# Post-norm decoder on eight cores: GpSimd's wide operations in pieces, samples innermost, value biases folded, a new order

**Profile.** One profiled execution on the slowest core, in us unless ns is written; L12 is line 12 of the kernel. 1 busy time (PEld: TensorE's weight loads), 2 busy tenths in 40 slices (PEclk: granted clock), 3 DMA queues, 4 the chain that ended last, 5 costly groups with the idle time before them and its releaser, 6 DMA issues.

```text
span 361.9 us, 13410 instructions; the slowest of 8 cores (355.9 to 362.4 us)
## 1 busy us (share of the span) xinstructions
PE 299.0 (83%) x5239; PEld 234.6 (65%) x5239; DVE 295.6 (82%) x837; ACT 230.7 (64%) x590; POOL 184.6 (51%) x345
## 2 busy tenths in 40 slices
PE   2987999997988983887888879988998997988592
PEld 2675665776877761776767868967785775654340
DVE  2553459888889899969857899999999998999995
ACT  2253567768887645586768859868987574645221
POOL 2692028472457295324708273685376362766353
PEclk9998999999998795599969999999999998969956
DMA  5134300002010010100101200000000000000000
GB/s 152 59 114 158 113 5 2 2 12 66 16 48 4 2 47 12 34 5 11 39 3 45 48 2 4 3 2 3 2 2 2 4 0 2 10 1 9 7 15 22
DMA packets 11094, 9.78 MB, mean 27 GB/s; under 512 B 1145, under 2 KB 10441, under 8 KB 10906
## 3 DMA queue, kind: packets, MB, share of 16 engines
q1 hardware_dynamic: 11034, 8.94, 8.7%
HBM read 5.29 MB, written 0.52 MB: 16 GB/s over the span
## 4 chain that ended last, share of the span: by engine, by line
DVE 44%; PE 34%; issue 11%; ACT 4%; DMA 4%; SPq 2%; POOL 0%; POOLq 0%; DVEq 0%; ACTq 0%
PE banks L989 6%; PE banks L743 5%; DVE slab L1518 4%; DVE stat L1455 3%; PE banks L974 3%; PE banks L859 3%; DMA arena<-arena 2%; PE banks L886 2%; DVE slab L1427 2%; DVE hbuf L1465 2%; DVE rmax L1432 2%; PE banks L869 2%; SPq L655 2%; PE banks L756 2%; DVE mix L1565 2%
## 5 line engine op out<-in xcount | busy, mean ns | idle before, releaser
L1242 ACT ACTIVATE arena<-banks 128x512 bf16<-128x512 f32 x80 | 44.9, 616 | 7.7 <-PE banks L974 4.3
L1751 POOL TENSOR_SCALAR rstd<-mv 128x1 f32<-128x1 f32 x56 | 12.4, 222 | 69.3 <-DVE mv L1456 67.4
L989 PE MATMUL banks<-arena 128*64 128x64 bf16 x1920 | 40.8, 202 | 6.7 <-issue 4.9
L989 PEld LDWEIGHTS banks<-arena 128*64 128x64 bf16 x1920 | 37.2, 117 | 11.0 <-issue 9.1
L1189 ACT ACTIVATE x<-hbuf,mv,rstd 128x128 f32<-128x128 f32 x48 | 23.9, 498 | 21.0 <-POOL mv L1756 20.8
L1762 POOL TENSOR_TENSOR slab<-slab,rmax 128x1024 f32<-128x1024 f32 x16 | 30.4, 1903 | 10.8 <-DVE rmax L1432 10.8
L1752 POOL TENSOR_TENSOR rstd<-rstd,mhalf 128x1 f32<-128x1 f32 x56 | 31.6, 565 | 4.7
L1248 ACT COPY slab<-banks 128x320 f32<-128x320 f32 x64 | 26.5, 434 | 10.8 <-PE banks L989 10.0
L1772 POOL TENSOR_TENSOR arena<-slab,hbuf 128x640 f32<-128x640 f32 x16 | 24.2, 1534 | 14.1 <-ACT slab L1248 13.0
L974 PE MATMUL banks<-arena,spread 81*128 81x128 f16 x320 | 27.7, 227 | 4.2 <-DVE slab L1414 1.5
L1185 ACT COPY slab<-banks 128x512 f32<-128x512 f32 x40 | 22.9, 588 | 11.1 <-PE banks L869 10.9
(11 more groups left out here) (237 smaller groups left out, 799.3 us busy)
## 6 DMA issues: line engine op xcount, KB each, us to landing
arena<-arena SPq DMA_DIRECT2D x16, 96.0 KB
arena<-arena SPq DMA_DIRECT2D x16, 94.5 KB
pack<-in_pack SPq DMA_DIRECT2D x1, 1378.0 KB, 7.3
pack<-in_pack SPq DMA_DIRECT2D x1, 969.0 KB, 6.1
pack<-in_pack SPq DMA_DIRECT2D x1, 568.5 KB, 7.0
x<-in_x SPq DMA_DIRECT2D x1, 512.0 KB, 5.4
slab<-in_ctx SPq DMA_DIRECT2D x1, 512.0 KB, 6.8
out<-x SPq DMA_DIRECT2D x8, 64.0 KB, 1.5
```

Of the source, the lines that this page charges most:

```text
L989: mm = pe.matmul(ps[b * S:(b + 1) * S, k * 64:(k + 1) * 64], onehot[t][:, n % 4 * NK + k, b * S:(b + 1) * S], rhs, start=(part == 0), stop ...
L1242: act.activation(onehot[t][:, at:at + 4, :].rearrange("p n q -> p (n q)"), ps, ACT.Relu).then_inc(did[f"g0_hot{u}"], 1)
```

**Starting point.**

| | before |
|---|---|
| median of 3 runs | 367.3 us (364.35 to 376.8) |
| profiled execution | 364.62 us; spans of the cores 355.9 to 362.4 us |
| granted TensorE clock, by core | 0.918 to 0.935 |
| PE busy (page) | 299.0 us, 83% |
| DVE busy | 295.6 us, 82%, 837 instructions |
| ACT busy | 230.7 us, 64%, 590 instructions |
| POOL busy | 184.6 us, 51%, 345 instructions |
| chain that ended last | DVE 44%, PE 34%, issue 11%, ACT 4%, DMA 4% |
| POOL subtraction of maxima, L1762 | 16 of 1903 ns |
| POOL products with sampled keys, L1772 | 16 of 1534 ns |
| POOL weighing of samples, L1777 | 8 of 2407 ns |

**Computes.**

```python
# a0 (16 heads of 8); a2 has the same form, with keys and values from ctx
v = heads(hidden_states @ Wv + bv)
probs = jax.nn.softmax(scores, axis=-1)
ctx = jnp.einsum('bhqk,bhkd->bhqd', probs, v)
h = ctx @ Wo + bo + hidden_states

# g0: five samples per query and head, between two neighbours each
w0 = (1.0 - dx)[..., None]
w1 = dx[..., None]
sk = 0.5 * (w0 * _gather_pad0(Kh, i0) + w1 * _gather_pad0(Kh, i1))
sv = 0.5 * (w0 * _gather_pad0(Vh, i0) + w1 * _gather_pad0(Vh, i1))
scores = jnp.einsum('bhqd,bhqkd->bhqk', Qh / math.sqrt(HD), sk)
attn = jax.nn.softmax(scores, axis=-1)
ctx = jnp.einsum('bhqk,bhqkd->bhqd', attn, sv)
```

**Modification.** The bias of the values is no longer added to them. Since the probabilities of a row sum to one, bv @ Wo is added once to the output bias (steps w_bx, w_bv, w_bvc, w_bo, w_boc: two small matmuls for a0 and two for a2, with their bias laid out by channel), and ACT copies the values of a0, a1 and a2 alike. POOL's subtraction of maxima is made in four pieces of 256 columns, the two products with keys in two pieces each (four of 320), the weighing in four pieces of 320 columns, which writes with the ten weighed samples side by side; DVE's sum then reads them side by side. The hat weights carry the factor 0.5 from the start, so that the doubling before the reciprocal goes and the exponential's scale changes. The small steps w_* of an engine share one semaphore. COST, LEAD and DEFER are replaced, and with them the order of nearly all steps on all engines.

```diff
-    steps += [(f"{l}_v", PE, v_needs, f"M {l}_v"), (f"{l}_vc", ACTE if wide else DVE, [f"{l}_v"]),
+    steps += [(f"{l}_v", PE, v_needs, f"M {l}_v"), (f"{l}_vc", ACTE, [f"{l}_v"]),
...
+    for n in range(2):
+        put("w_bx", n, POOL, [("w_half", 0)])
+        put("w_bv", n, PE, [("w_bx", n)], "M w_bv")
+        put("w_bvc", n, ACTE, [("w_bv", n)])
+        put("w_bo", n, PE, [("w_bvc", n)], "M w_bo")
+        put("w_boc", n, DVE, [("w_bo", n)])
...
-        steps[("a0_xb", t)][2].extend(halves)
+        steps[("a0_xb", t)][2].extend(halves + [("w_boc", 0)])
+        steps[("a2_xb", t)][2].append(("w_boc", 1))
+        if t >= TILES // 2:
+            steps[("g0_samc0", t)][2].extend(("w_bo", n) for n in range(2))
...
-LEAD = 3211
+LEAD = 5648
...
+def signal_of(engine, name):
+
+    return f"weights_by_{engine}" if name.startswith("w_") else name
...
+        def quarters(n):
+            return [slice(i * n // 4, (i + 1) * n // 4) for i in range(4)]
...
+                def values_bias(n):
+
+                    pe.wait_ge(*done("w_bx", n))
+                    pe.wait_ge(*emptied("w_bv", n))
+                    ps, full = slot("w_bv", n), filled("w_bv", n)[0]
+                    pe.matmul(ps[:, 0:1], bias_by_channel[n], half2[:, 0:1], start=True, stop=True).then_inc(full, 1)
+
+                def output_bias(n):
...
+                    pe.matmul(ps[:, 0:D], bias_columns[n], W[("a0_wo", "a2_wo")[n]], start=True, stop=True).then_inc(full, 1)
...
-                def values_wide(t):
+                def values(l, t):
+                    heads, d = heads_of[l]
                     act.wait_ge(*done("w_zero", 0))
-                    act.wait_ge(*filled("a1_v", t))
-                    ps = slot("a1_v", t)
+                    act.wait_ge(*filled(f"{l}_v", t))
+                    ps = slot(f"{l}_v", t)
                     for p, r in on_partition_halves():
-                        src = ps[r, 0:4 * S].rearrange("p (b n d) -> p b n d", b=2, d=D32)
-                        ins = act.copy(v32[t][r, :, :, p, 0:D32], src)
-                    ins.then_inc(did["a1_vc"], 1)
+                        src = ps[r, 0:heads * d].rearrange("p (b n d) -> p b n d", b=2, d=d)
+                        ins = act.copy(v_of[l][t][r, :, :, p, 0:d], src)
+                    ins.then_inc(did[f"{l}_vc"], 1)
...
-                    act.activation(hat[t], dist[t].rearrange("p e (n h) -> p n e h", h=2), ACT.Relu, scale=-1.0,
-                                   bias=1.0).then_inc(did["g0_hat"], 1)
+                    act.activation(hat[t], dist[t].rearrange("p e (n h) -> p n e h", h=2), ACT.Relu, scale=-0.5,
+                                   bias=phalf[:, :]).then_inc(did["g0_hat"], 1)
...
-                def values(l, t):
-                    heads, d = heads_of[l]
-                    dve.wait_ge(*done("w_zero", 0))
-                    dve.wait_ge(*filled(f"{l}_v", t))
-                    ps = slot(f"{l}_v", t)
-                    weights(dve, pack_of[l])
-                    v, n = v_of[l][t], heads // 2
-                    for p, r in on_partition_halves():
-                        src = ps[r, 0:2 * n * d].rearrange("p (b n d) -> p b n d", b=2, n=n)
-                        bias = spread(W[f"bc_{l}_bv"][r, :].rearrange("p (n d) -> p n d", n=n), 1, 2)
-                        ins = dve.tensor_tensor(v[r, :, :, p, 0:d], src, bias, ALU.add)
-                    ins.then_inc(did[f"{l}_vc"], 1)
+                def output_bias(n):
+                    dve.wait_ge(*filled("w_bo", n))
+                    total = W[("bc_a0_bo", "bc_a2_bo")[n]]
+                    dve.tensor_tensor(total, total, slot("w_bo", n)[:, 0:D], ALU.add).then_inc(did["w_boc"], 1)
...
-                    link(dve.tensor_scalar(rmax[t], rmax[t], 2.0, None, ALU.mult))
...
-                                      bigp[t].rearrange("p (n k w) -> p n w k", n=HP, k=2 * NK), AX,
+                                      bigp[t].rearrange("p (n w k) -> p n w k", n=HP, k=2 * NK), AX,
                                       ALU.add).then_inc(did["g0_sum"], 1)
...
-                    pool.tensor_tensor(by_head, by_head, spread(rmax[t], 2, S), ALU.subtract).then_inc(did[f"{l}_sub"], 1)
+                    for at in quarters(H16):
+                        ins = pool.tensor_tensor(by_head[:, at], by_head[:, at], spread(rmax[t][:, at], 2, S), ALU.subtract)
+                    ins.then_inc(did[f"{l}_sub"], 1)
...
                     for h in range(2):
-                        kin = samp[t].rearrange("p (n k h) w -> p n k h w", n=HP, h=2)[:, :, :, h, 0:D8]
-                        q4 = spread(q_tok[t].rearrange("p (n h d) -> p n h d", n=HP, h=2)[:, :, h, :], 2, 2 * NK)
-                        dst = bigp[t].rearrange("p (n k h d) -> p n k h d", n=HP, h=2, d=D8)[:, :, :, h, :]
-                        ins = pool.tensor_tensor(dst, kin, q4, ALU.mult)
+                        for n in (slice(0, HP // 2), slice(HP // 2, HP)):
+                            ins = pool.tensor_tensor(dst[:, n, :, h, :], kin[:, n, :, h, 0:D8],
+                                                     spread(by_query[:, n, h, :], 2, 2 * NK), ALU.mult)
...
                     pool.wait_ge(*done("g0_weights", t))
-                    pool.tensor_tensor(bigp[t].rearrange("p (n d) -> p n d", d=D8), samp[t][:, :, D8:2 * D8], spread(wts[t], 2, D8),
-                                       ALU.mult).then_inc(did["g0_weigh"], 1)
+                    vin, dst, weight = (samp[t].rearrange("p (n k h) w -> p n k h w", n=HP, h=2),
+                                        bigp[t].rearrange("p (n h d k) -> p n k h d", n=HP, h=2, d=D8),
+                                        wts[t].rearrange("p (n k h) -> p n k h", n=HP, h=2))
+                    for h in range(2):
+                        for n in (slice(0, HP // 2), slice(HP // 2, HP)):
+                            ins = pool.tensor_tensor(dst[:, n, :, h, :], vin[:, n, :, h, D8:2 * D8],
+                                                     spread(weight[:, n, :, h], 3, D8), ALU.mult)
+                    ins.then_inc(did["g0_weigh"], 1)
```

More of the change, by code:

```diff
@@ L242 @@
            "f0_o": "f0_add", "f1_xT": "f1_xTc", "f1_gs": "f1_score", "f1_y": "f1_mix", "f1_gT": "f1_gTc", "f1_o": "f1_add",
-           "w_down": "w_downc", "w_up": "w_upc"}
+           "w_bv": "w_bvc", "w_bo": "w_boc", "w_down": "w_downc", "w_up": "w_upc"}
 READ_BY.update({f"g0_eq{n}": f"g0_hot{n}" for n in range(10)} | {f"g0_sam{n}": f"g0_samc{n}" for n in range(HP)})
@@ L252 @@
 COST = {
-    "p_xT": (880, 1061), "p_qk": (962, 1125), "p_sq": (842, 1064), "p_bias": (303, 505), "p_sk": (1744, 1956),
-    "r": (1913, 2039), "rt": (993, 1065), "a0_s": (960, 1040), "w_lenT": (214, 283), "a0_v": (324, 452),
-    "w_qT": (258, 328), "a0_pT1": (437, 600), "a0_pT0": (489, 600), "w_cnT": (135, 205), "w_off": (601, 671),
[11 rows of a table removed]
-    "p_sqc": (598, 681), "w_len": (5021, 5106), "r_cb": (1203, 1288), "a0_vc": (612, 576), "w_cn": (2439, 2524),
[6 rows of a table removed]
-    "f1_add": (720, 826), "p_xTc": (476, 586), "p_own": (577, 687), "p_skc": (1031, 1141), "r_ca": (958, 1074),
[13 rows of a table removed]
-    "w_zero": (5245, 5294), "w_css": (515, 557), "w_table": (1384, 1419), "a0_qm": (520, 540), "a0_sub": (1869, 1902),
[5 rows of a table removed]
-    "a2_q": (180, 330), "a2_k": (180, 330), "w_down": (166, 300), "w_downc": (160, 266), "w_up": (860, 930),
-    "w_upc": (477, 590), "a0_lift": (1150, 1235), "a0_max": (1150, 1235), "a2_lift": (1150, 1235),
-    "a2_max": (1150, 1235), "a2_sub": (1869, 1902), "f1_y": (1740, 1820), "f1_mix": (1950, 2035),
+    "p_xT": (880, 1061), "p_qk": (881, 1024), "p_sq": (863, 1062), "p_bias": (261, 436), "p_sk": (1746, 1953),
+    "r": (1978, 2017), "rt": (928, 1061), "a0_s": (914, 1094), "w_lenT": (193, 283), "a0_v": (382, 452),
+    "w_qT": (238, 328), "a0_pT1": (493, 600), "a0_pT0": (437, 600), "w_cnT": (154, 224), "w_off": (480, 570),
[11 rows of a table added]
+    "p_sqc": (607, 680), "w_len": (4606, 4691), "r_cb": (1202, 1287), "a0_vc": (480, 500), "w_cn": (2676, 2749),
[6 rows of a table added]
+    "f1_add": (739, 823), "p_xTc": (476, 586), "p_own": (747, 687), "p_skc": (1030, 1140), "r_ca": (959, 1074),
[13 rows of a table added]
+    "w_zero": (5243, 5289), "w_css": (519, 561), "w_table": (1376, 1421), "a0_qm": (570, 612), "a0_sub": (2300, 2330),
[5 rows of a table added]
+    "a2_q": (232, 387), "a2_k": (232, 387), "w_down": (208, 298), "w_downc": (148, 258), "w_up": (1038, 1128),
+    "w_upc": (484, 594), "a0_lift": (1130, 1215), "a0_max": (1126, 1207), "a2_lift": (1108, 1211),
+    "a2_max": (1103, 1186), "a2_sub": (2300, 2330), "f1_y": (1723, 1886), "f1_mix": (2387, 2475), "w_bx": (650, 690),
+    "w_bv": (150, 250), "w_bvc": (180, 290), "w_bo": (220, 300), "w_boc": (200, 290),
 }
@@ L384 @@
 TABLE_LOAD = 1283
-LEAD = 3211
+LEAD = 5648
 FIRST = {"r": 2500}
 DEFER = {
[L388 to L392, removed]
[28 rows of a table removed]
```

(78 more changed lines are left out.)

**Outcome.** The kernel now needs 4.5% less time.

The changed kernel takes 350.2 us (median of 4 runs, 348.8 to 351.4) against 368.0 us for the kernel before (now 4 runs, 364.4 to 376.8); the ratio is 0.9546, 95% interval 0.9455 to 0.9638, so it is 3.6 to 5.5% faster. The forecast was 353 us.

The account below looks back on a forecast made before the run. VectorE (295 us busy of 362) and TensorE (301) were taken to bound the kernel nearly alike. About 27 us leave VectorE, about half shows as TensorE limits, 13 us off: 353 us, from 343 to 365 in 8 of 10 cases.

Parts of the forecast that it names:

- 27 us leave VectorE: On VectorE: value copies 9.1 us, doubling 1.4, sum over samples 7 and some 9 of waits, together about 27 us less.
- The pieces give back 9 us of hidden waits: VectorE operations waiting for long GpSimd ones: estimated 13 us excess, some 9 us back with pieces a quarter to half as long.
- Half of VectorE's time shows at the end: Whole kernel: TensorE's unchanged 301 us becomes the tighter limit, so about half of 27 us shows, 13 us off.
- Work that leaves for ScalarE, which has 131 us to spare, is mostly a gain: Value copies, 9.1 us on VectorE, go to ScalarE as plain copies; with 131 us spare there, mostly a gain.
- The new order adds or takes a few us: Order of nearly every step on all engines: moving it can add or take a few us.
- GpSimd pays about 13 us, mostly in its idle time: On GpSimd: 88 more instructions at 0.15 us, 13 us, mostly in idle time; each subtraction grows by some 0.4 us.
- the rival: Smaller pieces and strided writes lengthen GpSimd's links, the new order fills TensorE's gaps worse: 369 us; slower by over 2% 0.10.

**Why the prediction was right on the time and wrong on the way there.**

The forecast was 353 us, range 343 to 365, faster; 350.2 us were measured, ratio 0.9546.

**The main cause.** GpSimd's long operations (1.5 to 2.4 us each) kept VectorE operations from SBUF from finishing, and cutting them into pieces of 0.6 to 0.9 us freed VectorE. With these pieces alone in the kernel before, every engine's steps in the same order, the time fell to 354.0 us, ratio 0.9658 (0.9597 to 0.9718); that is 12 to 13 of the 17 to 18 us. VectorE's busy time fell from 295.6 to 281.8 us on one core with the same instructions, and what its instructions lasted beyond their shortest duration while a GpSimd operation ended fell from 25 to 13 us a core. A higher granted TensorE clock (0.945 for 0.919 on that core) came with it, an estimated 2 us of the gain. With the pieces made whole again in the changed kernel the time rose by 8.4 us to 358.5, and the longest 128x80 scaling from 433 to 1602 ns.

**Step by step.**

1. *27 us leave VectorE.* Right: 295.6 to 268.4 us on core 0, 27.2 us. The value copies (9.1), the doubling (1.4) and the sum over samples (2335 to 1470 ns, 6.9) came out as forecast from the rows. The remaining 9.8 us are the hidden waits of step 2.
2. *The pieces give back 9 us of hidden waits*, that is, of VectorE instructions that last until a GpSimd operation ends. Right in kind, and in the whole change near in size (9.8 us), but by luck: two errors cancel. The forecast took an excess of 13 us over groups it had not all read and gave two thirds of it back; the excess was 25 us a core, and about half came back: 13.8 us with the pieces alone in the old order. In the changed kernel, making the pieces whole again put only 5.3 us on VectorE. The groups that it had not counted are above all operations with two inputs in SBUF: those of the inner norm fell from 747 and 611 to 487 and 393 ns by the pieces alone. The scaling of 2001 ns, which the forecast set beside the subtraction of maxima, ran beside a weighing of 2.4 us (208.79 to 211.19 us; the scaling ended at 211.22), and the same scaling was held up in three of eight tiles, not in one.
3. *Half of VectorE's time shows at the end.* Wrong as a rule, and that it gave a good total is luck. Of 27.2 us, 17 to 18 showed in the changed kernel; with all the new operations in the old order VectorE was busy 29 us less and only 8 to 9 showed. Part by part: the pieces passed on 12 to 13 of 13.8 us, which fits that 11.8 us of hidden waits stood on the chain that ended last in the kernel before. The samples' layout and the doubling, another 7 us of VectorE, brought 1.8 us (354.0 to 352.2, the intervals overlap); by then TensorE led the chain, with 41% to 34%. Moving the values, 7.5 to 9 us of VectorE, brought nothing in the old order: alone it gave a ratio of 1.0056 (1.0015 to 1.0097), and added to the rest it took the kernel from 352.2 to 357.4 us. The forecast put one half for shares of 0.9, 0.25 and less than nothing.
4. *Work that leaves for ScalarE, which has 131 us to spare, is mostly a gain.* Wrong for the old order, as above. Spare time over the span says nothing on whether ScalarE is free at the moment when the values come. Why it costs there isn't settled: the copies were put in ScalarE's list where VectorE's had stood, and another place may do better; the folded bias with its small steps went with them in every run.
5. *The new order adds or takes a few us.* Wrong in size, and it is not a sum. With the operations of before the new order made 375.6 us (ratio 1.0264), 10 us slower; with all new operations it made 350.2 of 357.4 us, 7 faster. So 17 us lie between the two effects, and the order does good only with the operations it was made for. In the new order each part put back cost about as much as it put on VectorE, or more: values back on VectorE 10.8 us for 8.5 of VectorE, pieces made whole 8.4 for 5.3, samples outermost 6.7 for 7.8. That is not a sign of what each part had gained: together they make 25.9 us, more than the whole change brought.
6. *GpSimd pays about 13 us, mostly in its idle time.* Right: 184.6 to 199.1 us. A subtraction grew by 0.43 us, forecast 0.4; an instruction more cost 0.14 to 0.17 us, forecast 0.15; and the strided writes that the rival feared cost 10 ns a piece of 768.

The rival, 369 us by longer GpSimd steps and a worse fit of the order, did not come. A worse fit is real, as the old operations in the new order show (375.6 us), but only where order and operations are not made for each other.

What stays open: whether moving the values and the new order are worth anything together. Without these two the kernel takes 352.2 us (ratio 0.9622, 0.9547 to 0.9697), with them 350.2 (0.9546, 0.9455 to 0.9638); the measurement doesn't tell the two apart.

**What to carry to other kernels.**

Look for a group whose median is short and whose maximum is about the length of another engine's operation. It can be a wait without a semaphore, which counts as busy and stands in no row of waits; the timeline shows whether both end together. Where GpSimd works beside VectorE in SBUF, try its long operations in pieces; pieces of 0.6 to 0.9 us, at 0.3 to 0.5 us more on GpSimd for each step, bought 12 us of time here, and no other size was tried. And test parts of a change in the old order as well as by taking them out of the new one, since in a fitted order every part looks necessary.

**What the runs showed of the hardware.**

- VectorE scalings from SBUF, and operations with two inputs in SBUF, waited for the end of GpSimd's current operation: up to 2.0 us in a scaling of 0.23 us, up to 2.4 us in a two-input operation of 0.35 us. A scaling of the same 128x8 shape that reads PSUM took 226 ns in all eight tiles, three of them inside a GpSimd operation of 1.9 us.
- The pieces let VectorE in between: with products of 0.86 us in a row, VectorE operations end after 0.57, 0.78 and 0.82 us, so GpSimd's queue doesn't keep VectorE out from one piece to the next.
- VectorE's reduction of 1280 elements took 1470 ns with its ten terms side by side and 2319 to 2342 ns with a stride of 16 elements; GpSimd writing with a stride of 10 elements took 768 ns, and 758 with runs of eight side by side.
- An instruction more on GpSimd cost 0.14 to 0.17 us: 2.33 us in four pieces for 1.90 whole (1024 columns), 2.92 for 2.41 (1280 columns).
